# Paced small transfers in the recurrent layer, compact linear, binned and causal layers, and group weights requested layer by layer

### What is the reference?

```python
# L1_ffn: 8 LSTM experts over 64 steps, top-2 routing by mask and coefficient
def step(carry, xt):
    h, c = carry
    gates = xt @ Wi + h @ Wh + b
    i_, f_, g_, o_ = jnp.split(gates, 4, axis=-1)
    c = sigmoid(f_) * c + sigmoid(i_) * jnp.tanh(g_)
    h = sigmoid(o_) * jnp.tanh(c)
# L2_attn: causal linear attention over the 16 places of each row, 8 heads of 16, gated
# L2_ffn:  8 experts, one 128x128 matrix each; the expert is picked by the bin of feature 0
# L3_attn: causal softmax attention over the 16 places, 8 heads of 64
# L3_ffn:  grouped attention, 8 groups x 16 heads
```

### Which lines change?

In the recurrent layer the far masks come in 14 pieces of four steps each, the weights of the later layers in pieces of 256 columns, about one per step, and the coefficients in four pieces near the end; two of the eight input-weight corrections move ahead of the mask's transposes. The linear and causal layers compute scores for spans of 32 tokens rather than 128, with four times as many smaller matmuls; the causal layer turns its probabilities with one VectorE transpose instead of eight on TensorE. The binned layer spreads the bins over TensorE, multiplies the input by them, and lets TensorE sum over the experts, which takes the sum off VectorE. The group weights are requested over the linear, binned, causal and grouped layers.

```diff
@@ -844,6 +844,8 @@
                     ins.then_inc(s["bias"], 1)
 
 
+SPAN = 32
...
+def span(q):
+    return slice(q * SPAN, (q + 1) * SPAN)
+
+
+def span_order(np):
 
     t = np.arange(P)
-    return ((t[:, None] // PLACES == t[None, :] // PLACES) & (t[:, None] <= t[None, :])).astype(np.float32)
+    other = t[:, None] // SPAN * SPAN + np.arange(SPAN)
+    return t[:, None], other, t[:, None] // PLACES == other // PLACES
...
-            for group in range(W1_BUFS):
-                if group < G_BUFS:
-                    load_group(sp, c, A, group)
-                load_group_w1(sp, c, A, group)
+            load_group(sp, c, A, 0)
+            load_group_w1(sp, c, A, 0)
...
+            dve.wait_ge(s["qkps"], 2)
+            for u in range(LGROUPS, 2 * LGROUPS):
+                v.tensor_scalar(QK[:, u, :], projected(u), w("qkn_b")[:, u:u + 1], None, ALU.add).then_inc(s["k"], 1)
...
-            v.tensor_tensor(S[:, :, :, :], psS[:, :, 0:LGROUPS * P].rearrange("p j (a t) -> p j a t", t=P),
-                            w("mask").unsqueeze(1).unsqueeze(1).broadcast_to([P, PER_GROUP, LGROUPS, P]), ALU.mult
+            v.tensor_tensor(S[:, :, :, :], psS[:, :, 0:LGROUPS * SPAN].rearrange("p j (a t) -> p j a t", t=SPAN),
+                            w("mask").unsqueeze(1).unsqueeze(1).broadcast_to([P, PER_GROUP, LGROUPS, SPAN]), ALU.mult
                             ).then_inc(s["s"], 1)
             dve.wait_ge(s["ops"], 1)
             dve.wait_ge(s["gate"], 1)
-            v.tensor_tensor(ctx[:, :, :], psV[:, 0:LGROUPS * P].rearrange("p (a t) -> p a t", t=P), gate[:, :, :],
-                            ALU.mult).then_inc(s["ctx"], 1)
+            v.tensor_tensor(ctx[:, :, :].rearrange("p a (q t) -> p a q t", t=SPAN),
+                            psS[:, :, LGROUPS * SPAN:2 * LGROUPS * SPAN].rearrange("p q (a t) -> p a q t", t=SPAN),
+                            gate[:, :, :].rearrange("p a (q t) -> p a q t", t=SPAN), ALU.mult).then_inc(s["ctx"], 1)
             dve.wait_ge(s["biased"], 1)
             dve.wait_ge(s["out"], 1)
             v.tensor_tensor(c.T[:, 0, :], c.T[:, 0, :], psT[:, 0:P], ALU.add)
...
                     rows = slice(j * HEAD_SLOT, (j + 1) * HEAD_SLOT)
-                    ins = mm(psS[:, j, g * P:(g + 1) * P], QK[rows, LGROUPS + g, :], QK[rows, g, :],
-                             start=True, stop=True)
+                    for q in range(SPANS):
+                        ins = mm(psS[span(q), j, g * SPAN:(g + 1) * SPAN], QK[rows, LGROUPS + g, span(q)],
+                                 QK[rows, g, span(q)], start=True, stop=True)
             ins.then_inc(s["sps"], 1)
+            for u in range(2 * LGROUPS, LINEAR_UNITS):
+                ins = project(u)
+            ins.then_inc(s["nps"], 1)
             pe.wait_ge(s["v"], 1)
...
+            load_group(sp, c, A, 1)
...
-            o.after(v.tensor_tensor(K[:, :], above[:, 0:n_exp], above[:, 1:n_exp + 1], ALU.subtract))
+            v.tensor_tensor(K[:, :], above[:, 0:n_exp], above[:, 1:n_exp + 1], ALU.subtract).then_inc(s["k"], 1)
+            dve.wait_ge(s["xT"], 1)
             for half in range(2):
                 experts = slice(half * n_exp // 2, (half + 1) * n_exp // 2)
-                dve.wait_ge(s["out"], half + 1)
-                ins = v.tensor_tensor(picked[:, experts, :], psE[:, experts, :],
-                                      K[:, experts].unsqueeze(2).broadcast_to([P, n_exp // 2, P]), ALU.mult)
-            o.after(ins)
-            o.after(v.tensor_reduce(total[:, :], picked[:, :, :].rearrange("p e d -> p d e"), AX, ALU.add))
-            v.tensor_tensor(c.T[:, 0, :], c.T[:, 0, :], total[:, :], ALU.add)
+                dve.wait_ge(s["spread"], half + 1)
+                v.tensor_tensor(picked[:, experts, :], psE[:, experts, :],
+                                XT[:, :].unsqueeze(1).broadcast_to([P, n_exp // 2, P]), ALU.mult
+                                ).then_inc(s["picked"], 1)
+            dve.wait_ge(s["out"], 1)
+            v.tensor_tensor(c.T[:, 0, :], c.T[:, 0, :], psO[:, 0:P], ALU.add)
 
         @block.tensor
         def _(pe):
 
-            bias_products(c, psK, False).then_inc(s["kbqps"], 1)
+            mm = nc.tensor.matmul
             pe.wait_ge(s["x"], 1)
             nc.tensor.transpose(psT[:, 0:P], X[:, 0, :], c.ident[:, :]).then_inc(s["xps"], 1)
-            pe.wait_ge(s["xT"], 1)
-            for half in range(2):
-                experts = slice(half * n_exp // 2, (half + 1) * n_exp // 2)
-                nc.tensor.matmul(psE[:, experts, :].rearrange("p e d -> p (e d)"), XT[:, :],
-                                 W[:, half * HALF:(half + 1) * HALF], start=True, stop=True).then_inc(s["out"], 1)
+            pe.wait_ge(s["k"], 1)
+
+            for e in range(n_exp):
+                ins = mm(psE[:, e, :], K[:, e:e + 1].broadcast_to([P, P]), c.ident[:, :], start=True, stop=True)
+                if e % (n_exp // 2) == n_exp // 2 - 1:
+                    ins.then_inc(s["spread"], 1)
+            bias_products(c, psK, False).then_inc(s["kbqps"], 1)
+            for e in range(n_exp):
+                if e % (n_exp // 2) == 0:
+                    pe.wait_ge(s["picked"], e // (n_exp // 2) + 1)
+                ins = mm(psO[:, 0:P], picked[:, e, :], W[:, e * P:(e + 1) * P], start=e == 0, stop=e == n_exp - 1)
+            ins.then_inc(s["out"], 1)
...
+            load_group_w1(sp, c, A, 1)
...
-            act.wait_ge(s["pps"], 3)
-            a(V[:, :], psP[:, 2, :], ACT.Copy).then_inc(s["v"], 1)
-            act.wait_ge(s["top"], 1)
-            for h in range(CHEADS):
-                ins = a(pr[:, h, :], L[:, h, :], ACT.Exp, bias=top[:, h:h + 1], accum_out=total[:, h:h + 1])
-                if h % 4 == 3:
-                    ins.then_inc(s["exp"], 1)
-            act.wait_ge(s["tps"], 1)
-            a(prT[:, 0:4, :].rearrange("p h t -> p (h t)"), psT[:, 0, :], ACT.Copy).then_inc(s["pT"], 1)
             act.wait_ge(s["vps"], 1)
-            a(vals[:, :, :], psO[:, :, :], ACT.Copy).then_inc(s["vals"], 1)
+            a(V[:, :], psV, ACT.Copy).then_inc(s["v"], 1)
+            act.wait_ge(s["sub"], 1)
+            a(pr[:, :, :], L[:, :, :], ACT.Exp, scale=float(CDIM) ** -0.5).then_inc(s["exp"], 1)
...
-            o.after(v.scalar_tensor_tensor(L[:, :, :], psS[:, :, :].rearrange("p a (b t) -> p (a b) t", t=P),
-                                           float(CDIM) ** -0.5, w("mask").unsqueeze(1).broadcast_to([P, CHEADS, P]),
-                                           ALU.mult, ALU.add))
-            v.tensor_reduce(top[:, :], L[:, :, :], AX, ALU.max, negate=True).then_inc(s["top"], 1)
+            o.after(v.tensor_tensor(L[:, :, :].rearrange("p (r a) t -> p r a t", r=2),
+                                    psS[:, :, 0:CPAIRS * SPAN].rearrange("p r (a t) -> p r a t", t=SPAN),
+                                    w("mask").unsqueeze(1).unsqueeze(1).broadcast_to([P, 2, CPAIRS, SPAN]), ALU.add))
+            o.after(v.tensor_reduce(top[:, :], L[:, :, :], AX, ALU.max))
+            v.tensor_tensor(L[:, :, :], L[:, :, :], wide(top[:, :]), ALU.subtract).then_inc(s["sub"], 1)
+            dve.wait_ge(s["exp"], 1)
+            o.after(v.tensor_reduce(total[:, :], pr[:, :, :], AX, ALU.add))
+            o.after(v.reciprocal(inv[:, :], total[:, :]))
+            v.tensor_tensor(pr[:, :, :], pr[:, :, :], wide(inv[:, :]), ALU.mult).then_inc(s["pr"], 1)
+            dve.wait_ge(s["pr"], 1)
+            v.transpose(prT[:, :, :].rearrange("p h t -> p (h t)"), pr[:, :, :].rearrange("p h t -> p (h t)")
+                        ).then_inc(s["pT"], 1)
             dve.wait_ge(s["keys_ps"], 1)
             v.tensor_copy(c.M[:, :], psM[:, 0:LATENT]).then_inc(s["products"], 1)
             v.tensor_tensor(c.m_bias[:, :], psM[0:LATENT, LATENT:LATENT + 1],
                             c.tail["g_pre"][0:LATENT, next_at["aw1_b"][0]:next_at["aw1_b"][1]], ALU.add
                             ).then_inc(s["products"], 1)
-            for half in range(2):
-                hs = slice(half * 4, half * 4 + 4)
-                dve.wait_ge(s["exp"], half + 1)
-                o.after(v.reciprocal(inv[:, hs], total[:, hs]))
-                v.tensor_tensor(pr[:, hs, :], pr[:, hs, :], inv[:, hs].unsqueeze(2).broadcast_to([P, 4, P]), ALU.mult
-                                ).then_inc(s["norm"], 1)
-            dve.wait_ge(s["tps"], 2)
-            v.tensor_copy(prT[:, 4:8, :].rearrange("p h t -> p (h t)"), psT[:, 1, :]).then_inc(s["pT"], 1)
...
-                    ins = mm(psS[:, r, pair * P:(pair + 1) * P], QK[rows, 0, pair, :], QK[rows, 1, pair, :],
-                             start=True, stop=True)
+                    for q in range(SPANS):
+                        ins = mm(psS[span(q), r, pair * SPAN:(pair + 1) * SPAN], QK[rows, 0, pair, span(q)],
+                                 QK[rows, 1, pair, span(q)], start=True, stop=True)
...
-            for half in range(2):
-                pe.wait_ge(s["norm"], half + 1)
```

(157 more changed lines are left out.)

31 lines of the change are left out of this document (18 added, 13 removed).

### What does the profiler show before the change?

How to read it: one execution, slowest core, us unless ns; L and a number is a source line. 1 busy time by engine, 2 the same in 40 slices (tenths; PEclk the granted TensorE clock), 3 DMA queues, 4 the chain that set the end, 5 groups by cost and what they waited for, 6 DMA issues and landing times. The chain is left out here.

```text
span 1070.3 us, 27851 instructions; the slowest of 8 cores (1049.8 to 1070.3 us)
## 1 busy us (share of the span) xinstructions
PE 817.7 (76%) x12111; PEld 588.8 (55%) x12111; DVE 714.7 (67%) x1582; ACT 425.5 (40%) x1062; POOL 115.6 (11%) x98
## 2 busy tenths in 40 slices
PE   4566547788794765938569889998997677999876
PEld 1111112323442455937449789988986456687654
DVE  4567665999584589977538868987885332445634
ACT  0000006862164653612135445554552134576544
POOL 0000010000002000000140000000000004674620
PEclk9899988799796888558769989999998568899978
DMA  9999920000102895000070211011000921235200
GB/s 274 322 342 343 341 93 0 0 0 1 48 1 73 213 229 162 1 2 4 0 245 5 66 60 39 25 46 58 5 5 8 337 113 47 91 130 205 80 1 2
DMA packets 17259, 107.39 MB, mean 100 GB/s; under 512 B 1985, under 2 KB 6513, under 8 KB 7281
## 3 DMA queue, kind: packets, MB, share of 16 engines
q1 hardware_dynamic: 17138, 105.62, 30.6%
HBM read 88.73 MB, written 0.11 MB: 83 GB/s over the span
## 5 line engine op out<-in xcount | busy, mean ns | idle before, releaser
L1601 PE MATMUL lstm_psG<-lstm_wi_less,lstm_xm 128*32 128x128 f32 x4096 | 147.6, 274 | 11.6 <-issue 10.9
L1612 PE MATMUL lstm_psG<-lstm_w,lstm_hT 128*32 128x128 f32 x4032 | 146.8, 277 | 6.1 <-issue 4.3
L1601 PEld LDWEIGHTS lstm_psG<-lstm_wi_less,lstm_xm 128*32 128x32 f32 x4096 | 122.9, 110 | 16.1 <-issue 14.3
L322 PE MATMUL emb_acc<-gene_ring 128*64 128x512 f32 x312 | 82.3, 655 | 63.3 <-DVE gene_ring L299 63.3
L299 DVE TENSOR_TENSOR gene_ring<-gene_ring 128x2048 f32<-128x2048 f32 x39 | 89.4, 2292 | 54.4 <-DMA gene_ring<-in_genes 54.3
L1612 PEld LDWEIGHTS lstm_psG<-lstm_w,lstm_hT 128*32 128x32 f32 x4032 | 114.3, 110 | 17.1 <-issue 7.2
L322 PEld LDWEIGHTS emb_acc<-gene_ring 128*64 128x64 f32 x312 | 20.5, 146 | 124.3 <-DVE gene_ring L299 98.2
L561 DVE TENSOR_TENSOR_SCAN mamba_state<-mamba_dA,mamba_du 128x1088 f32<-128x1088 f32 x32 | 74.3, 2399 | 0.1
L1420 ACT ACTIVATE lstm_cellt<-lstm_cell 128x128 f32<-128x128 f32 x128 | 39.7, 310 | 77.1 <-DVE lstm_cell L1522 77.1
L615 PE MATMUL mamba_psO<-mamba_state,mamba_wa 128*128 128x512 f32 x128 | 62.1, 612 | 9.6 <-DVE mamba_state L561 9.6
L1416 ACT ACTIVATE lstm_sig<-lstm_psG 128x256 f32<-128x256 f32 x128 | 49.2, 384 | 46.3 <-PE lstm_psG L1612 45.2
(11 more groups left out here) (466 smaller groups left out, 1526.1 us busy)
## 6 DMA issues: line engine op xcount, KB each, us to landing
gene_ring<-in_genes SPq DMA_DIRECT2D x39, 1120.0 KB, 16.7
group_w_ring<-in_g_w SPq DMA_DIRECT2D x8, 2048.0 KB, 11.5
delta_y_rolled<-delta_y SPq DMA_DIRECT2D x16, 896.0 KB, 5.5
group_ring<-in_g_qkv SPq DMA_DIRECT2D x8, 1224.5 KB, 8.8
lstm_w<-in_lstm SPq DMA_DIRECT2D x1, 2560.0 KB
lstm_w<-in_lstm SPq DMA_DIRECT2D x1, 2048.0 KB, 9.0
lstm_maskB<-lstm_mask_rows SPq DMA_DIRECT2D x1, 2048.0 KB, 12.9
lstm_maskB<-lstm_mask_rows SPq DMA_DIRECT2D x1, 1536.0 KB, 10.5
```

The costliest lines, as they stand in the source:

```text
L322: ins = nc.tensor.matmul(acc[half * ROWS:(half + 1) * ROWS, q * HALF:(q + 1) * HALF], rows[:, EMB + P:EMB_ROW], rows[:, lo:lo + HALF], sta ...
L1601: ins = mm(gate_rows(t % 2, g, j, chunk), rows, columns_of(WI, e, chunk), start=j == 0, stop=alone and j == MEMBERS - 1)
L1612: ins = mm(gate_rows(t % 2, g, j, chunk), rows, columns_of(w("wh"), e, chunk), start=False, stop=j == MEMBERS - 1)
```

### How fast was the old version?

| | |
|---|---|
| median of 3 runs | 1076.01 us (1072.5 to 1076.09) |
| the profiled execution | 1072.05 us; span of its slowest core 1070.3 us |
| spans of the 8 cores | 1049.8 to 1070.3 us, granted clock 0.864 to 0.895 |
| recurrent steps, from the first to the last tanh of the cell | 563.7 to 816.5 us |
| busy share of the span | PE 76%, VectorE 67%, ScalarE 40%, GpSimd 11% |

### What was predicted before the run?

The kernel was taken as a chain of layers, where savings count only if they end the wait. Terms -8 - 2.2 - 3.5 - 1.5 + 1.5 = -13.7 us gave 1062, leaned back to 1063 us, range 1048 to 1078 us.

### Did it help?

Change in run time: +6.2%.

The changed kernel takes 1143.84 us (median of 4 runs, 1138.82 to 1147.85) against 1076.05 us before (4 runs): slower, ratio 1.062 with a 95% interval of 1.0565 to 1.0673. The profiled core of after is core 2, with a span of 1139.7 us.

A forecast was written before the change was run, and what follows sets the result against it.

The forecast's parts named there:

- That TensorE's instructions come late beside large transfers: Recurrent steps: 15.2 us of unexplained TensorE waits beside large transfers were taken for instructions arriving late behind the data.
- The step that failed: Recurrent steps: the two worst stretches lose 10.7 us of half steps; small paced pieces should give back about 8 us.
- The term of -8 us: Recurrent steps: the saving expected from small paced pieces in place of the large mask and weight transfers.
- The strongest way to the other side: Recurrent steps: 14 short-run mask transfers each cost a half step, 25 us in all, about 1090 us; slower 0.12.
- The preparation of the recurrent layer: Recurrent layer's start: two of eight corrections move into TensorE's idle time ahead of the masks, saving 2.2 us of 8.86.
- The causal layer: Causal layer: quarter-sized tiles bring 1.22 us operations to about 0.4 us and TensorE's transposes go; 3.5 us saved.
- The linear layer: Linear layer: 1.5 us saved, for the same reason as in the causal layer, smaller tiles.
- The binned layer: Binned layer: TensorE has a 3.78 us series of expert products twice, VectorE loses only its reduction; 1.5 us added.
- The group weights: Later layers: the group weights, though requested later, should still come in time; no term in the sum.
- 3.5 us had been summed for these parts: Later layers together: causal 3.5 us saved, linear 1.5 us saved, binned 1.5 us added.

### Why was the prediction wrong?

**The main cause.** The far masks of the recurrent layer were cut into 14 pieces of 256 KB, each made of 2048 runs (separate stretches of consecutive bytes) of 128 bytes: 16 masks for each of 128 partitions. While such a piece is served, for some 8 us, no block of TensorE's instructions arrives; TensorE uses up one block per step of 3.57 us (64 blocks in 64 steps), runs dry, and pauses, for 5.00 us in the stall looked at closely and for 9.9 us at the most. Then it works at 1.2 GHz, for 4 us in that stall. The same pieces at the same steps, laid out as 128 runs of 2 KB, took 1053.7 us instead of 1143.8: the short runs cost about 90 us. In the kernel before, those short-run pieces alone raised the time from 1077.8 to 1163.8 us.

**That TensorE's instructions come late beside large transfers,** as the prediction took them to, was right, and it was the mechanism that decided the case. In the trace of before, this is the stretch from 608 to 616 us, under the 2 MB mask transfer (packets, MB, share of 16 engines):

```profile
DMA packets 1711, 1.75 MB, mean 219 GB/s; under 512 B 0, under 2 KB 1711, under 8 KB 1711
...
q1 hardware_dynamic: 1711, 1.75, 91.1%
```

There is no instruction packet in these 8 us either, and TensorE then waits 4.79 us.

**The step that failed: small pieces were taken to give back about 8 us, because what hurts was taken to be a transfer's size.** The 2 MB transfer has 2048 runs of 1 KB; a piece of 256 KB has 2048 runs of 128 bytes. The piece takes 8.7 us to land and the large transfer 12.9 us, so an eighth of the bytes takes two thirds of the time, 14 times over. The gap between two instruction blocks is 9.0 us beside the 2 MB transfer and 7.4 to 11.0 us beside each piece after the first two. The term of -8 us was +70.7 us (median over the cores, 255.0 to 325.7 us). With long runs the same pacing brought the steps to 243.2 us, -11.8 us: pacing is worth what was hoped, if the runs are long.

**What the number of runs does is lengthen the service.** Transfers of only 128 runs hold the instructions back too. The weights of a later layer in the kernel before, 1.4 MB in 128 runs of 11 KB, were requested at 736.0 us and landed 6.2 us later; from 736 to 741 us no instruction packet moved, the gap was 6.9 us, and TensorE then waited 2.67 us:

```profile
## 3 DMA queue, kind: packets, MB, share of 16 engines
q1 hardware_dynamic: 131, 1.38, 75.6%
issues: line engine op xcount, KB each, median us to landing
g_pre_w<-in_g_pre SPq DMA_DIRECT2D x1, 1405.0 KB, 6.2
```

```profile
743.96 0.31 PE L1612 MATMUL lstm_psG<-lstm_w,lstm_hT 128*32 128x128 f32 x3 [2.67 <-issue]
```

The other three weight transfers of before (0.5 to 1.1 MB, 128 runs each) took 3.7 to 5.5 us to land; in each the next instruction block came 0.5 to 0.8 us before the landing, and TensorE waited 1.1 us at the most. So the hold lasts as long as a transfer is served, and the number of runs matters through that time: 256 KB took 8.7 us in 2048 runs and 3.3 us in 128.

**The strongest way to the other side was named rightly and priced wrongly.** The prediction saw the 128-byte runs, but charged a half step (the turn of one of the two expert groups, 1.78 us) for each piece, 25 us in all, and gave slower a chance of 12%. The price stood in the trace: beside the 2 MB transfer, also of 2048 runs, 4 of 8 half steps were missing, 7.1 us. Twelve pieces in the steps at 7.1 us make 85 us, and the trace of after shows 10.64 - 3.57 = 7.1 us for the step looked at closely, 9.5 us for step 9, and 11.7 us for step 1, beside the first two pieces.

**A third of the cost is not seen as waiting.** Issue waits grew by 57.7 us (15.2 to 72.9) on the profiled cores and the steps by 83.3 us. In the one stall looked at closely (a step of 10.64 us) the part that is not waiting, 2 us of 7.1, falls where the granted clock is 0.50 after the pause. How the remaining 25.6 us divide between this and the restart of the chain of the two expert groups was not measured.

**The preparation of the recurrent layer** was to gain 2.2 us by moving two of eight weight corrections into TensorE's idle time. It gained 4.3 us on the profiled cores (30.8 to 26.5 us, and by as much in the medians over the cores). The two that moved filled the idle time with 3.76 us of work; the six that stayed then took 5.42 us at a granted clock of 1.00, where the eight had taken 8.86 us at 0.80, and the mask's transposes ahead of them took 1.11 us at 0.92 instead of 1.88 us at 0.50. The clock, which the estimate left out, gave much of the rest.

**The causal layer** was to gain 3.5 us and gained 7.1 us (23.28 to 16.20 us). Its VectorE operations fell from 1.22 to 0.42 us as estimated, and the four times as many matmuls cost nothing: 64 records with 32 columns took 0.76 us for the scores and 0.85 us for the values, where 16 with 128 columns took 1.20 and 1.98 us. Part of that is the clock: it was 0.95 and 0.50 before, 0.99 and 1.00 after, and the output matmuls behind them, which were not changed, fell from 2.07 us at 0.50 to 1.44 us at 0.75. The chain from the first mask operation to the value products, in which none of these lies, fell from 8.63 to 3.77 us. The prediction had let the matmuls take some of the gain back.

**The linear layer** was to gain 1.5 us and lost 0.7 us on the profiled cores (13.42 to 14.14 us) and 2.6 us in the medians (11.28 to 13.85 us). Its smaller operations are faster as well (VectorE's on the scores 0.42 us for 1.23), but TensorE then paused 2.07 us ahead of its last output matmul, and 1.3 to 2.2 us there on all 8 cores, on none before. It has the same signs as the stalls of the steps: from 903 to 910 us, while the first group weights (1.2 and 2 MB) kept the DMA engines 96% busy, no 16 KB instruction packet moved, and one began at 910.09 us, 2.5 us ahead of the end of the pause. Four times the matmuls may also bring the end of an instruction block into this layer: before, the next block was not fetched until 10.6 to 17.5 us after the recurrent layer's last addition, so at the layer's end or behind it. Nothing was run to test this.

**The binned layer** was to lose 1.5 us and lost 2.5 us (11.26 to 13.76 us, on the profiled cores and in the medians). On the profiled core TensorE has 3.78, 3.43 and 3.76 us of work in a row, at a granted clock of 0.50, where VectorE lost a reduction of 1.87 us. That two series would cost more than a reduction saves was the reason given; that it hangs on the clock was not. The same layer took 10.04 us on the two cores of after whose granted clock was 0.71 in it, less than the 11.26 us of before, and 13.76 us on the six at 0.50; with the recurrent layer put back it took 10.0 to 10.4 us on four cores at 0.68 to 0.71, and 13.76 us on four at 0.50.

**The group weights** were to come in time, and no cost of their later requests shows: the stretch behind the causal layer changed by less (+1.8 us in the medians) than it differs between two kernels that have it alike (2.4 us). With the recurrent layer put back and only the later layers changed, the kernel took 1072.4 us against 1077.8, a gain of 0.36% (0.14% to 0.58%), or 3.9 us; 3.5 us had been summed for these parts. That the sum fits is luck: the causal layer gained about twice its term, and the linear layer went the other way.

**How the instruction blocks move.** The Trainium skill, Runtime: NRT & Kernel Launch, section Instruction fetch mechanics, says that an engine's instructions are refilled in blocks of 16 KiB, 256 instructions each, fetched by a DMA queue of its own, and that the cost of a crossing is mostly hidden. The first part agrees: 97 packets with 1.59 MB on that queue over the whole kernel, 16 KB each. The second holds here only while no long transfer is in the way: beside a short-run piece a crossing cost 5.00 us of pause. The Trainium skill, DMA: Bandwidth & Descriptors, section Queues, rings and completion order, says that each DMA engine takes turns between its queues packet by packet, a packet being 9 to 17 descriptors as a rule and 64 at the most. If each run is one descriptor, a piece gives each of 16 engines 128 of them in 8.5 us, so by that page an instruction block would wait, as an estimate, 0.6 to 1.1 us and 4.3 us at the most; in the trace of after the gap was 8.7 us, and from 662 to 669 us no block moved while the engines were 23% busy. So turns of this kind alone do not account for the hold. Where the blocks are held was not found.

### What carries over to other kernels?

Before you cut a transfer up, ask how long each piece will take to land, and count its runs (partitions times separate pieces per partition) for that, not its bytes alone: a piece of 256 KB in 2048 runs did about as much harm as a transfer of 2 MB in 2048 runs, and the same pieces with one run per partition turned +6% into -2%. Here TensorE, which uses up a block of instructions every 3.57 us, ran dry beside such transfers; whether slower engines do was not looked at. In the kernel before, transfers that landed in up to 5.5 us cost it waits of 1.1 us at the most and one of 6.2 us cost 2.67 us; the pieces of 128-byte runs, which took 8 us and more, cost 3.0 to 9.9 us. Look for waits with no releaser beside the landing of a transfer, and price each piece by the stall that an existing transfer with as long a service already shows.

### What did the runs show of the hardware?

- A transfer kept TensorE's instruction blocks away for about its whole service: with 2048 runs of 128 bytes (DMA engines 23% busy), with 2048 runs of 1 KB (91% busy) and with 128 runs of 11 KB (76% busy). Where all transfers of masks, weights and coefficients beside the steps had 128 runs and 256 KB at the most (landing in 2.0 to 4.9 us), TensorE's longest unexplained wait was 1.0 us.
- The granted clock was 1.00 ahead of a pause of 5.00 us and 0.50 behind it; it was back at 1.00 about 4 us after work began again (0.50 from 672 to 676 us, 28 matmuls in 0.96 us from 677 us).
- 64 records of 32-row, 32-column tiles with 32 columns each took 0.88 us in the linear layer's scores, 14 ns apiece, against 1.24 us for 16 records with 128 columns, both at a granted clock of 0.50: quartering the work this way is cheap for TensorE itself.
